# Slot one-hots spread between small operations, and a reordered hand-over from attention to experts

## The chip, the cores and the metric

One core of one Trainium2 chip runs the kernel. The metric is the device time of one execution in microseconds (us). A core has TensorE (PE, matrix products), VectorE (DVE), ScalarE (ACT) and GpSimd (POOL), which run their own instruction streams in order and wait for each other on semaphores, and queues of DMA transfers (those issued by the sync engine are called SP here). SBUF is the on-chip memory, PSUM the banks that TensorE writes.

## What is computed

Two layers over 8 samples of 256 tokens with 256 features: causal cross-attention with 16 heads of 16, then a mixture of 8 experts with two choices per token and a capacity of 512 rows per expert.

```python
x = x + attention(layernorm(x), ctx, ctx)      # scores masked: j < i, or i == j == 0
xt = layernorm(x).reshape(2048, 256)
topv, topi = top_k(softmax(xt @ wg), 2); topv = topv / sum(topv)
flat = one_hot(topi.T, 8).reshape(2 * 2048, 8)
pos = sum((cumsum(flat, 0) - 1) * flat, -1)    # place in the expert's queue; valid if < 512
disp[topi, pos] += xt                          # 8 x 512 x 256
h = relu(disp @ w1 + b1); y = h @ w2 + b2      # 256 -> 1024 -> 256
x = x + sum(gate * y[topi, pos], 1)
```

## The kernel before

The program has two blocks with a barrier of all engines between them: `attention` and `experts`. Every product in float32 is split in a high and a low part (three matmuls).

`attention` is a software pipeline written out by hand: `step(s)` for s = 0 to 8 on each engine (B = 8 samples). For sample s, four groups g of four heads go through scores (`b_scores`, into one set of PSUM banks, `prob_score`), exponential on ScalarE (`exp`, L615, into the buffer `PT[g % 2]`), the causal mask on GpSimd (`mask`, L455 to L457), and the product with the values (`values` on TensorE, L1307 and L1308); ScalarE copies two groups at a time out of PSUM into `OT` (also called `values`, L621). TensorE turns OT (`turn_values`, L1326), VectorE normalises (L902, L904), TensorE turns the result (`turn_last`), ScalarE rounds its high part `aT_hi`, VectorE subtracts to get the low part `aT_lo` (`split_attention`, L863), and the output product follows (`folded_outputs`, L1485; in the last two samples it also makes the router's logits). Rows of sample s are finished in step s + 1, so step 7 scores sample 7, and step 8 finishes it and makes the dispatch.

The dispatch turns the choices into a table of gather indices. Tokens are 16 tiles of 128; the first 14 are "early" (EARLY = 14), the two of the last sample "late". For every early tile and choice (28 in all), VectorE writes a one-hot matrix of the place within a group of 128, `in_slot` (128x128 bf16, L1093, by `early_slots`), while GpSimd and ScalarE write `in_tile` from `eq` (L437, L689); TensorE multiplies them (`early_table`, L1523). The late tiles need the last logits: `last_rows`, the one-hots of the experts (`late_onehot`, L1010), the counts on TensorE (`late_counts`), then `late_places` on VectorE: a chain of small operations (L1034 to L1042) in which `then` makes each wait on a semaphore for the one before it, four slots (L1049) and `late_table` (L1540). `late_tiles` (L428) and `late_gate` (L432) are GpSimd's part. `gather_rows` writes the indices (L1061 to L1064).

On the sync queue, step 8 stores the early gates, the last normalised rows, the late gates (L327) and the last rows of x (L328), and then waits for all of its stores ahead of the barrier. In `experts`, GpSimd gathers four tiles of 128 rows per expert (L1830), TensorE turns them (L1974), ScalarE and VectorE split them into XT_hi and XT_lo (L1868, L1916, two operations of 512 columns each), and TensorE runs layer 1 (L1989) and layer 2 (L2001, L2012). Results are scattered with addition into the output (L1843).

## Time and profile before

| | us |
|---|---|
| median of 3 runs (lowest, highest) | 414.64 (414.23, 418.91) |
| span of the profiled execution | 414.4 |
| PE busy | 363.7 (88%) |
| DVE busy | 293.7 (71%) |
| POOL busy | 213.7 (52%) |
| ACT busy | 189.7 (46%) |

All times in the rows below are of the profiled execution, from the start of its span. A row of a timeline gives start, duration, engine, line of the kernel, operation, output and inputs, shapes and count; what stands in brackets is how long the engine was idle before it, and what ended that. A busy share is an average over stages with different limits, so a change is weighed in its own stage.

### The profile page before, as it was taken

Reading aid. Unit: us, or ns where it says so; the run is one execution under the profiler, and the core shown is the slowest. Engines: PE = TensorE matmul, PEld = TensorE weight load, DVE = VectorE, ACT = ScalarE, POOL = GpSimd, SP = SyncE. Lnnn points to the kernel's source line nnn. Section 1 sums busy time; section 2 is a strip of 40 time slices with the busy share of each in tenths; the row PEclk is TensorE's granted clock in tenths of the full one; section 3 lists DMA queues with packets and bytes.
Section 4 is the critical chain, followed back from the end, with each engine's and each line's share of the span. In section 5 each row is a group of like instructions: output and inputs, shape, how many; then the busy total and the mean of one; then the engine's idle time right before and its main releaser. Section 6 shows DMA issues by size and latency. Waiting matters only on the chain. (4 is left out here: it accounts for less than half of the span.)

```text
span 414.4 us, 8242 instructions
## 1 busy us (share of the span) xinstructions
PE 363.7 (88%) x3024; PEld 314.2 (76%) x3046; DVE 293.7 (71%) x660; ACT 189.7 (46%) x265; POOL 213.7 (52%) x309
## 2 busy tenths in 40 slices
PE   3787889999999999986229999999999999999991
PEld 3666687878887876764118999989898898989891
DVE  6686778788887778768634777776777787776840
ACT  4434557565656566655115245263635244362400
POOL 8669866767676554262274018082644618060622
PEclk9999999999999999995556999999999999999996
DMA  8875816252707073405237019092554719040323
GB/s 208 231 196 170 215 30 171 61 163 72 205 2 202 5 196 125 150 8 165 52 79 278 0 22 279 21 261 58 191 124 137 182 31 276 15 59 2 39 28 37
DMA packets 38333, 49.17 MB, mean 119 GB/s; under 512 B 7154, under 2 KB 34196, under 8 KB 37268
## 3 DMA queue, kind: packets, MB, share of 16 engines
q1 hardware_dynamic: 29652, 34.93, 28.7%
q0 software_dynamic: 6144, 8.33, 10.8%
q10 hardware_dynamic: 2496, 5.38, 4.4%
q8 instruction: 24, 0.39, 0.4%
q14 instruction: 17, 0.14, 0.1%
HBM read 27.60 MB, written 8.41 MB: 87 GB/s over the span
## 5 line engine op out<-in xcount | busy, mean ns | idle before, releaser
L1843 POOL DMA_INDIRECT out_dram<-Y,scatter_idx x32 | 51.3, 1603 | 106.6 <-DVE Y L1958 91.2
L1878 ACT ACTIVATE hr<-ps,b_sb 128x512 f32<-128x512 f32 x64 | 43.2, 687 | 99.8 <-PE ps L1989 63.9
L896 DVE TENSOR_REDUCE nm<-ps 128x2 f32<-128x512 f32 (+1 forms) x96 | 62.6, 682 | 15.0 <-PE ps L1274 13.9
L2001 PE MATMUL ps<-w_hi,h_hi 128*128 128x256 f32 x224 | 63.2, 282 | 0.0
L2001 PE MATMUL ps<-w_lo,h_hi 128*128 128x256 f32 x224 | 62.6, 279 | 0.0
L2001 PE MATMUL ps<-w_hi,h_lo 128*128 128x256 f32 x224 | 62.5, 279 | 0.0
L615 ACT ACTIVATE PT<-ps 128x1536 f32<-128x1536 f32 x32 | 46.5, 1453 | 24.3 <-PE ps L1291 23.7
L1933 DVE CAST h_hi<-hr 128x512 fp32r<-128x512 f32 x60 | 27.2, 453 | 40.1 <-ACT hr L1878 40.0
L1989 PE MATMUL ps<-XT_hi,w_hi 128*128 128x512 f32 x128 | 51.7, 404 | 1.5 <-DVE XT_lo L1916 1.5
L1989 PE MATMUL ps<-XT_hi,w_lo 128*128 128x512 f32 x128 | 51.5, 402 | 0.0
L1989 PE MATMUL ps<-XT_lo,w_hi 128*128 128x512 f32 x128 | 51.4, 401 | 0.0
L2001 PEld LDWEIGHTS ps<-w_hi,h_lo 128*128 128x128 f32 x224 | 42.1, 188 | 1.5
L2001 PEld LDWEIGHTS ps<-w_hi,h_hi 128*128 128x128 f32 x224 | 42.0, 188 | 1.6
L1935 DVE TENSOR_TENSOR h_lo<-hr,h_hi 128x512 fp32r<-128x512 f32 x60 | 41.7, 695 | 2.1
L2001 PEld LDWEIGHTS ps<-w_lo,h_hi 128*128 128x128 f32 x224 | 42.2, 189 | 0.0
L1830 POOL DMA_INDIRECT Xg<-xn_rows,gather_idx x32 | 33.3, 1040 | 13.4 <-issue 9.7
L1989 PEld LDWEIGHTS ps<-XT_lo,w_hi 128*128 128x128 f32 x128 | 24.7, 193 | 5.9
L1989 PEld LDWEIGHTS ps<-XT_hi,w_hi 128*128 128x128 f32 x128 | 24.7, 193 | 5.8 <-issue 1.9
L1989 PEld LDWEIGHTS ps<-XT_hi,w_lo 128*128 128x128 f32 x128 | 24.8, 193 | 3.9
L455 POOL TENSOR_SCALAR_AFFINE_SELECT PT<-PT 128x4 f32<-128x4 f32 x32 | 6.6, 205 | 34.9 <-ACT PT L615 34.8
L1307 PE MATMUL ps<-PT,V 128*32 128x256 f32 x256 | 21.1, 390 | 3.2 <-POOL PT L457 2.0
L1274 PE MATMUL ps<-mask,identb 128*128 128x256 bf16 (+1 forms) x74 | 21.3, 288 | 0.0
(262 smaller groups left out, 889.7 us busy)
## 6 DMA issues: line engine op xcount, KB each, us to landing
raw<-in_L_ffn_w_dram SPq DMA_DIRECT2D x12, 1024.0 KB, 8.2
raw<-in_L_ffn_w_dram ACTq DMA_DIRECT2D x4, 1024.0 KB, 6.0
c_sb<-in_ctx_dram SPq DMA_DIRECT2D x8, 256.0 KB, 3.2
out_dram<-x_all SPq DMA_DIRECT2D x8, 256.0 KB, 3.5
xn_rows<-x2n SPq DMA_DIRECT2D x7, 256.0 KB, 3.2
x_all<-in_x_dram SPq DMA_DIRECT2D x1, 1280.0 KB, 6.2
w_lo<-k_h SPq DMA_DIRECT2D x9, 128.0 KB, 2.9
w_hi<-q_h SPq DMA_DIRECT2D x9, 128.0 KB, 2.9
```

What stands on the lines that cost most here:

```text
L455: pool.affine_select(p0[:, :, 0:1], p0[:, :, 0:1], [[0, HPG], [0, 1]], ALU.is_ge, 0.0, base=0, channel_multiplier=-1)
L615: act.activation(PT[g % 2][:, :], prob_score, ACT.Exp, scale=float(HD) ** -0.5).then_inc(exp_done, 1)
L896: dve.tensor_reduce(nm[:, tile, h:h + count], max_bank[u % 2].rearrange("p (h j) -> p h j", h=count), AX_X, ALU.max, negate=True).then_inc ...
L1274: pe.matmul(diag, identb[:, :], mask1[:, :, :] if tile else mask0[:, :, :], start=False, stop=True, skip_group_check=True).then_inc(a_done, 1)
L1307: pe.matmul(out, V[s % 2][:, 0, h, :], PT[g % 2][:, hh * S:(hh + 1) * S], start=True, stop=False)
L1830: pool.indirect_dma_start(Xg[q][:, j, :], None, xn_rows[:, :], bass.IndirectOffsetOnAxis(ap=gather_idx[:, ST * e + j:ST * e + j + 1], axis ...
L1843: pool.indirect_dma_start(out_rows[:, :], bass.IndirectOffsetOnAxis(ap=scatter_idx[:, ST * e + j:ST * e + j + 1], axis=0), Y[q][:, j, :], ...
L1878: act.activation(hr[c % 2][:, :], h_bank[c % 4], ACT.Relu, bias=b1_sb[q][:, c:c + 1]).then_inc(hr_ready, 1)
L1933: dve.tensor_copy(h_hi_of(e, c), hr[c % 2][:, :]).then_inc(hh_ready, 1)
L1935: dve.tensor_tensor(h_lo_of(e, c), hr[c % 2][:, :], h_hi_of(e, c).bitcast(F32), ALU.subtract).then_inc(hl_ready, 1)
L1989: last = pe.matmul(h_bank[c % 4], w[q][:, k, c, :], a[q][:, k, :], start=(n == 1), stop=(n == 6))
L2001: last = pe.matmul(y_bank[j // 2][:, (j % 2) * D:(j % 2 + 1) * D], a[c % 4][:, j * P:(j + 1) * P], w[q][:, c, :], start=(c == 0 and n == 0 ...
```

## The change

- A third probability buffer for s >= 1, laid over `w_raw`, which is free from sample 1's third group on; `probs(s, g)` picks the buffer, and the waits of `exp` follow.
- Order in step 7. TensorE: the second small router product (`pre_router(1)`) stands behind the second scores, the fourth scores ahead of the second values, `early_counts` ahead of the third values. ScalarE: one copy of the router products instead of two, the fourth exponential ahead of the copy of the first values, the early ratios ahead of the normalised rows, with a wait for the power results. VectorE: `early_gates` at the end of step 7 instead of behind the slots of step 8.
- The 28 early slots, formerly 7 ahead of `aT_lo` and 21 behind it, stand 3 ahead, 9 behind, 4 between the two logit sums, and 12 in `late_places`.
- TensorE runs the first quarter of the early table ahead of `late_counts`. GpSimd writes the last tiles ahead of the last gate.
- The sync queue no longer waits for the stores of x ahead of the barrier; GpSimd waits for them ahead of the first scatter.
- The first expert's rows are turned and split in two pieces: the first three tiles, and the fourth in a bank of its own.

ScalarE in step 7, from the first exponential on (PT and w_raw are probability buffers, pre the router products, OT the values). Before:

```order
L615 ACTIVATE PT<-ps 128x1536
L593 ACTIVATE aT_hi<-ps 128x512
L615 ACTIVATE PT<-ps 128x1536
L590 ACTIVATE pre<-ps 128x16
L615 ACTIVATE PT<-ps 128x1536
L621 ACTIVATE OT<-ps 128x512
L615 ACTIVATE PT<-ps 128x1536
L590 ACTIVATE pre<-ps 128x16
L621 ACTIVATE OT<-ps 128x512
L599 ACTIVATE x2n<-x_all,rs 128x256 x2
L666 ACTIVATE ratio<-dl_all 128x12
L662 ACTIVATE ratio<-dl_all,rs 128x1 x2
```

After:

```order
L621 ACTIVATE PT<-ps 128x1536
L597 ACTIVATE aT_hi<-ps 128x512
L621 ACTIVATE PT<-ps 128x1536
L594 ACTIVATE pre<-ps 128x32
L621 ACTIVATE w_raw<-ps 128x1536
L621 ACTIVATE PT<-ps 128x1536
L627 ACTIVATE OT<-ps 128x512 x2
L673 ACTIVATE ratio<-dl_all 128x12
L668 ACTIVATE ratio<-dl_all,rs 128x1 x2
L603 ACTIVATE x2n<-x_all,rs 128x256 x2
```

The fourth exponential now stands ahead of both copies of values, and the ratios ahead of the rows x2n.

VectorE in step 8 around the low part of the attention (eq is the comparison that the slots follow, x_all the row sums, lg the logits). Before:

```order
L1088 TENSOR_TENSOR eq<-grp,iota_g 128x2x448
L1093 TENSOR_SCALAR in_slot<-iota_s,spart 128x128 x7
L863 TENSOR_TENSOR aT_lo<-ps,aT_hi 128x512
L1093 TENSOR_SCALAR in_slot<-iota_s,spart 128x128 x21
L1068 TENSOR_SCALAR den<-ratio 128x14
L1069 RECIPROCAL gates<-den 128x14
L1071 TENSOR_TENSOR gates<-gates,ratio 128x14
L986 TENSOR_TENSOR x_all<-ps,x_all 128x256
```

After:

```order
L1096 TENSOR_TENSOR eq<-grp,iota_g 128x2x448
L1103 TENSOR_SCALAR in_slot<-iota_s,spart 128x128 x3
L869 TENSOR_TENSOR aT_lo<-ps,aT_hi 128x512
L1103 TENSOR_SCALAR in_slot<-iota_s,spart 128x128 x9
L993 TENSOR_TENSOR x_all<-ps,x_all 128x256
L997 BN_STATS st<-x_all 128x6
L1001 BN_AGGR mv<-st 128x2
L1012 TENSOR_TENSOR lg<-ps,pre 128x8
L1103 TENSOR_SCALAR in_slot<-iota_s,spart 128x128 x4
L1012 TENSOR_TENSOR lg<-ps,pre 128x8
```

Four slots moved from ahead of aT_lo to behind it, and sixteen from behind the low part to after the first logits; the gates (den, gates) left this place.

VectorE in step 8 from the late one-hots on (late_base to late_grp is the chain of places). Before:

```order
L1010 TENSOR_TENSOR late_onehot<-expert_all,iota_e 128x32
L1034 TENSOR_TENSOR late_base<-ps,late_onehot 128x32
L1036 TENSOR_REDUCE late_pos<-late_base 128x4
L1037 TENSOR_SCALAR late_pos<-late_pos 128x2
L1038 TENSOR_SCALAR late_c<-late_pos 128x4
L1040 SCALAR_TENSOR_TENSOR late_c<-late_pos,late_c 128x4 x2
L1041 SCALAR_TENSOR_TENSOR late_grp<-expert_all,late_c 128x4
L1042 SCALAR_TENSOR_TENSOR late_spart<-late_c,late_pos 128x4
```

After:

```order
L1017 TENSOR_TENSOR late_onehot<-expert_all,iota_e 128x32
L1103 TENSOR_SCALAR in_slot<-iota_s,spart 128x128 x2
L1042 TENSOR_TENSOR late_base<-ps,late_onehot 128x32
L1103 TENSOR_SCALAR in_slot<-iota_s,spart 128x128
L1044 TENSOR_REDUCE late_pos<-late_base 128x4
L1103 TENSOR_SCALAR in_slot<-iota_s,spart 128x128 x2
L1045 TENSOR_SCALAR late_pos<-late_pos 128x2
L1103 TENSOR_SCALAR in_slot<-iota_s,spart 128x128
L1046 TENSOR_SCALAR late_c<-late_pos 128x4
L1103 TENSOR_SCALAR in_slot<-iota_s,spart 128x128 x2
L1048 SCALAR_TENSOR_TENSOR late_c<-late_pos,late_c 128x4
L1103 TENSOR_SCALAR in_slot<-iota_s,spart 128x128
```

One or two slots moved behind each operation of the chain, and two ahead of it.

The diff, cut to its core:

```diff
+    PT.append(w_raw[:, :, :, :].rearrange("p n k m -> p (n k m)")[:, 0:HPG * (S + P)])
...
+    def probs(s, g):
+
+        return PT[g % 2] if s == 0 else PT[(GROUPS * (s - 1) + g) % 3]
...
-            sp.wait_ge(x2_stored, 16 * B)
...
+                    late_tiles()
                     late_gate()
-                    late_tiles()
...
+            def copy_pre():
+                act.wait_ge(pre_done, 2)
+                act.activation(pre[:, :, :, :].rearrange("p n t e -> p (n t e)"), ps[:, 1, 0:4 * EXPERTS], ACT.Copy).then_inc(pre_ready, 1)
...
                 act.wait_ge(b_done, GROUPS * s + g + 1)
-                if g >= 2:
+                if s == 0 and g >= 2 or s == 1 and g < 2:
                     act.wait_ge(av_done, GROUPS * s + g - 1)
-                elif not first(s, 1):
-                    act.wait_ge(av_done, GROUPS * (s - 1) + g + 3)
-                act.activation(PT[g % 2][:, :], prob_score, ACT.Exp, scale=float(HD) ** -0.5).then_inc(exp_done, 1)
+                elif s == 1 and g == 2:
+                    act.wait_ge(w_lo_ready, 4)
+                elif s >= 1:
+                    act.wait_ge(av_done, GROUPS * s + g - 2)
+                act.activation(probs(s, g)[:, :], prob_score, ACT.Exp, scale=float(HD) ** -0.5).then_inc(exp_done, 1)
...
+                act.wait_ge(ln2_pow, 4 * (B - 1))
...
                     exp(s, 0)
                     round_attention(s)
                     exp(s, 1)
-                    copy_pre(0)
+                    copy_pre()
                     exp(s, 2)
+                    exp(s, 3)
                     values(s, 0)
-                    exp(s, 3)
-                    copy_pre(1)
                     values(s, 1)
+                    early_ratio()
                     normalise_x2(s)
-                    early_ratio()
                     prefetch(3)
...
-            def then(ins):
+            def then(ins, lo=0, hi=0):
 
                 chain[0] += 1
                 ins.then_inc(chained, 1)
+                early_slots(lo, hi)
                 dve.wait_ge(chained, chain[0])
...
             def late_places():
+                early_slots(16, 18)
                 dve.wait_ge(late_counted, 1)
                 then(dve.tensor_tensor(late_base[:, :, :, :].rearrange("p e k t -> p (e k t)"), late_count.rearrange("p n t -> p (n t)"),
-                                       late_onehot[:, :, :, :].rearrange("p e k t -> p (e k t)"), ALU.mult))
-                then(dve.tensor_reduce(late_pos[:, :, :].rearrange("p k t -> p (k t)"), late_base[:, :, :, :].rearrange("p e k t -> p (k t) e"), AX_X, ALU.add))
-                then(dve.tensor_scalar(late_pos[:, 1, :], late_pos[:, 1, :], -1.0, float(CAP - 1), ALU.mult, ALU.add))
-                then(dve.tensor_scalar(late_c3[:, :, :], late_pos[:, :, :], float(P), None, ALU.is_ge))
+                                       late_onehot[:, :, :, :].rearrange("p e k t -> p (e k t)"), ALU.mult), 18, 19)
+                then(dve.tensor_reduce(late_pos[:, :, :].rearrange("p k t -> p (k t)"), late_base[:, :, :, :].rearrange("p e k t -> p (k t) e"), AX_X, ALU.add), 19, 21)
+                then(dve.tensor_scalar(late_pos[:, 1, :], late_pos[:, 1, :], -1.0, float(CAP - 1), ALU.mult, ALU.add), 21, 22)
+                then(dve.tensor_scalar(late_c3[:, :, :], late_pos[:, :, :], float(P), None, ALU.is_ge), 22, 24)
                 for n in range(2, CAP // P):
-                    then(dve.scalar_tensor_tensor(late_c3[:, :, :], late_pos[:, :, :], float(n * P), late_c3[:, :, :], ALU.is_ge, ALU.add))
-                then(dve.scalar_tensor_tensor(late_grp[:, :, :], expert_all[:, :, EARLY:], float(CAP // P), late_c3[:, :, :], ALU.mult, ALU.add))
+                    then(dve.scalar_tensor_tensor(late_c3[:, :, :], late_pos[:, :, :], float(n * P), late_c3[:, :, :], ALU.is_ge, ALU.add), 22 + n, 23 + n)
+                then(dve.scalar_tensor_tensor(late_grp[:, :, :], expert_all[:, :, EARLY:], float(CAP // P), late_c3[:, :, :], ALU.mult, ALU.add), 26, 28)
...
+            def early_slots(lo, hi):
+
+                for n in range(lo, hi):
+                    k, t = divmod(n, EARLY)
+                    dve.tensor_scalar(in_slot[:, k, t, :], iota_s[:, :], spart[:, k, t:t + 1], None, ALU.is_equal).then_inc(in_slot_ready, 1)
...
+                    early_gates()
                 elif s == B:
                     normalise(s, 0)
                     normalise(s, 1)
                     early_groups()
-                    early_slots(0, 0)
+                    early_slots(0, 3)
                     split_attention(s)
-                    early_slots(0, 1)
-                    early_slots(1, 0)
-                    early_slots(1, 1)
-                    early_gates()
+                    early_slots(3, 12)
                     add_rows(s, 0)
                     sum_logits(s, 0)
+                    early_slots(12, 16)
                     last_rows()
                     late_places()
                     late_gate()
...
+                pe.wait_ge(in_slot_ready, k * EARLY + (n + 1) * EARLY // 2)
...
+                    early_table(0, 0)
                     late_counts()
-                    early_table(0, 0)
...
                     pre_router(0)
                     turn_attention(s)
                     b_scores(s, 1)
+                    pre_router(1)
                     values(s, 0)
                     b_scores(s, 2)
                     folded_outputs(s)
+                    b_scores(s, 3)
                     values(s, 1)
-                    b_scores(s, 3)
+                    early_counts()
                     values(s, 2)
-                    early_counts()
-                    pre_router(1)
                     values(s, 3)
...
+    first_turned = sem("first_turned")
+    fourth_bank = ps[:, 7, 0:2 * P].rearrange("p (k i) -> p k i", k=2)
+    PIECES = [(slice(0, (ST - 1) * P), ps[:, 0:2, 0:(ST - 1) * P]), (slice((ST - 1) * P, CAP), fourth_bank)]
...
                 pool.wait_ge(sidx_ready, 1)
+                if e == 0:
+                    pool.wait_ge(persist["x2_stored"], 16 * (TILES // 2))
...
-            turn_rows(0, 0)
+            for n, (cols, turned) in enumerate(PIECES):
+                act.wait_ge(first_turned if n == 0 else xt_done, 1)
+                act.activation(XT_hi[0][:, :, cols], turned, ACT.Copy).then_inc(xt_hi_ready, 1)
...
+            for n, (cols, turned) in enumerate(PIECES):
+                dve.wait_ge(xt_hi_ready, n + 1)
+                dve.tensor_tensor(XT_lo[0][:, :, cols], turned, XT_hi[0][:, :, cols].bitcast(F32), ALU.subtract).then_inc(xt_lo_ready, 1)
...
                     for k in range(2):
-                        last = pe.transpose(xt_bank[:, k, j * P:(j + 1) * P], Xg[q][:, j, k * P:(k + 1) * P], ident[:, :])
+                        to = fourth_bank[:, k, :] if e == 0 and j == ST - 1 else xt_bank[:, k, j * P:(j + 1) * P]
+                        last = pe.transpose(to, Xg[q][:, j, k * P:(k + 1) * P], ident[:, :])
+                    if e == 0 and j == ST - 2:
+                        last.then_inc(first_turned, 1)
...
-                            pe.wait_ge(xt_lo_ready, 2 * e + k + 1)
+                            pe.wait_ge(xt_lo_ready, 2 * e + k + 1 if e > 0 else 2)
```

## Rows read from the trace of the kernel before

**Rows 1.** Chain that ended last, in order of time: start us, us, what

```profile
217.80 7.20 PE ps L1989 x18
```

**Rows 2.** Windows: stretch, its us, PE, PEld, DVE, ACT, POOL busy (count), PEclk, DMA, GB/s

```profile
200.00:202.00 2.00, 1.30 (x43) 1.25 (x44) 1.54 (x11) 0.65 (x2) 1.49 (x6) 0.50 0.01 4
223.00:224.00 1.00, 1.00 (x4) 0.77 (x3) 0.00 (x0) 0.71 (x2) 0.93 (x1) 0.56 0.90 341
```

**Rows 3.** Timeline of ACT, step 7, exponentials 1 to 3 (the first is 0)

```profile
176.84 1.45 ACT L615 ACTIVATE PT<-ps 128x1536 f32<-128x1536 f32 x1 [0.44 <-PE ps L1291]
...
179.22 1.46 ACT L615 ACTIVATE PT<-ps 128x1536 f32<-128x1536 f32 x1 [0.85 <-PE ps L1291]
...
182.31 1.45 ACT L615 ACTIVATE PT<-ps 128x1536 f32<-128x1536 f32 x1
```

**Rows 4.** Timeline of PE, step 8, first and last of 12 matmuls

```profile
193.97 0.59 PE L1485 MATMUL ps<-wo_hi,aT_hi 128*128 128x264 f32 x1 [3.52 <-DVE aT_lo L863]
...
196.56 0.42 PE L1485 MATMUL ps<-wo_lo,aT_hi 128*128 128x264 f32 x1
```

**Rows 5.** Timeline of DVE, step 8, slots and low part

```profile
190.62 2.70 DVE L1093 TENSOR_SCALAR in_slot<-iota_s,spart 128x128 bf16<-128x128 bf16 x7
193.24 0.68 DVE L863 TENSOR_TENSOR aT_lo<-ps,aT_hi 128x512 fp32r<-128x512 f32 x1
193.84 3.49 DVE L1093 TENSOR_SCALAR in_slot<-iota_s,spart 128x128 bf16<-128x128 bf16 x21
...
197.81 0.42 DVE L986 TENSOR_TENSOR x_all<-ps,x_all 128x256 f32<-128x256 f32 x1
...
198.83 0.22 DVE L1005 TENSOR_TENSOR lg<-ps,pre 128x8 f32<-128x8 f32 x2
```

**Rows 6.** Timelines: one slot alone (us 192.0 to 192.3), and POOL beside it

```profile
191.69 0.98 DVE L1093 TENSOR_SCALAR in_slot<-iota_s,spart 128x128 bf16<-128x128 bf16 x1
...
190.78 1.84 POOL L437 TENSOR_TENSOR Qs<-eq,iota_k 128x448 bf16<-128x448 bf16 x2 [3.67 <-DVE eq L1088]
```

**Rows 7.** Timeline of DVE, step 8, late chain

```profile
200.97 0.19 DVE L1034 TENSOR_TENSOR late_base<-ps,late_onehot 128x32 f32<-128x32 f32 x1 [0.33 <-PE ps L1532]
...
201.44 0.17 DVE L1037 TENSOR_SCALAR late_pos<-late_pos 128x2 f32<-128x2 f32 x1
201.64 0.17 DVE L1038 TENSOR_SCALAR late_c<-late_pos 128x4 f32<-128x4 f32 x1
...
202.44 0.16 DVE L1042 SCALAR_TENSOR_TENSOR late_spart<-late_c,late_pos 128x4 f32<-128x4 f32 x1
202.51 0.28 DVE L1044 TENSOR_TENSOR eq<-late_grp,iota_g 128x128 bf16<-128x128 bf16 x1
```

**Rows 8.** Timeline of POOL, step 8, one power operation and the late tiles

```profile
201.27 0.59 POOL L421 TENSOR_TENSOR rs<-ve,half 128x1 f32<-128x1 f32 x1
...
203.96 0.40 POOL L428 TENSOR_TENSOR late_in_tile<-eq,iota_k 128x128 bf16<-128x128 bf16 x1
```

**Rows 9.** SP's last stores, and DMA issues of 196 to 218 with us to landing

```profile
204.03 0.37 SPq L327 DMA_DIRECT2D xn_rows<-gates  x1
204.44 0.47 SPq L328 DMA_DIRECT2D out_dram<-x_all  x1
...
out_dram<-x_all SPq DMA_DIRECT2D x1, 256.0 KB, 2.2
...
xn_rows<-gates SPq DMA_DIRECT2D x1, 2.0 KB, 1.6
```

**Rows 10.** Timelines of PE, ACT and DVE, the first expert's rows

```profile
214.25 0.69 PE L1974 MATMUL ps<-ident,Xg 128*128 128x128 f32 x2 [0.50 <-DMA Xg<-xn_rows,gather_idx]
215.60 0.69 PE L1974 MATMUL ps<-ident,Xg 128*128 128x128 f32 x2 [0.67 <-DMA Xg<-xn_rows,gather_idx]
...
216.33 1.08 ACT L1868 ACTIVATE XT_hi<-ps 128x512 fp32r<-128x512 f32 x2 [13.09 <-PE ps L1974]
...
216.96 1.29 DVE L1916 TENSOR_TENSOR XT_lo<-ps,XT_hi 128x512 fp32r<-128x512 f32 x2 [6.98 <-ACT XT_hi L1868]
```

More of the change, by code:

```diff
@@ L1089, in early_groups @@
                                   iota_g[:, :].unsqueeze(1).unsqueeze(1).broadcast_to([P, TOPK, EARLY, SLOTS]), ALU.is_equal).then_inc(eq_ready, 1)
-            def early_slots(k, n):
-                for t in range(n * EARLY // 2, (n + 1) * EARLY // 2):
-                    last = dve.tensor_scalar(in_slot[:, k, t, :], iota_s[:, :], spart[:, k, t:t + 1], None, ALU.is_equal)
-                last.then_inc(in_slot_ready, 1)
+            def early_slots(lo, hi):
+                for n in range(lo, hi):
+                    k, t = divmod(n, EARLY)
+                    dve.tensor_scalar(in_slot[:, k, t, :], iota_s[:, :], spart[:, k, t:t + 1], None, ALU.is_equal).then_inc(in_slot_ready, 1)
             def split_context(s):
@@ L1306, in values @@
                     out = value_bank[VW * hh:VW * hh + VW, (g % 2) * S:(g % 2) * S + S]
-                    pe.matmul(out, V[s % 2][:, 0, h, :], PT[g % 2][:, hh * S:(hh + 1) * S], start=True, stop=False)
-                    last = pe.matmul(out[:, P:S], V[s % 2][:, 1, h, :], PT[g % 2][:, HPG * S + hh * P:HPG * S + (hh + 1) * P],
+                    pe.matmul(out, V[s % 2][:, 0, h, :], probs(s, g)[:, hh * S:(hh + 1) * S], start=True, stop=False)
+                    last = pe.matmul(out[:, P:S], V[s % 2][:, 1, h, :], probs(s, g)[:, HPG * S + hh * P:HPG * S + (hh + 1) * P],
                                      start=False, stop=True)
@@ L2083, in program @@
             "started": sem("started"),
+            "x2_stored": sem("x2_stored"),
         }
```

17 lines of the change are left out of this document (5 added, 12 removed).

## Prediction

> **What bounds the kernel now.** I read three views. The chain of waits followed back from the end, in time order, gives the large shape [rows 1]: from 217.80 us on, the second half (the experts) is TensorE without a pause, so nothing is gained there except by starting it earlier. Ahead of that start lies the dispatch: the last attention sample, the routing tables, the barrier between the two blocks, the first gather. The windows view shows TensorE's granted clock there [rows 2]: at its lower level (1.2 GHz, half of 2.4) in the dispatch, and until about 223.9 us (a mean of 0.56 over 223 to 224), so the first 6.1 us of expert work run at half rate. Third come the engine timelines of 176 to 218 us, where each term below is read. The sum is a lead at 217.80: every us taken out of the path to that matmul comes off the span.
>
> **1. Third probability buffer and order of the last sample (s = 7).** Exponentials 1 to 2 start 2.38 us apart (176.84 to 179.22), 2 to 3 are 3.09 us apart (to 182.31) [rows 3]. 2.38 is the pace set by one score bank: exponential, then next scores, then next exponential. The extra 0.71 is there because TensorE does values(1) ahead of scores(3) (the buffer that exponential 3 writes is read by values(1)), and ScalarE copies values 0 ahead of exponential 3. Both orders change, so exponential 3 starts 0.71 earlier, and what follows (mask, last values, turn, normalise) with it: **-0.71**. The moved second small router product (8 matmuls) lands where TensorE waits for the first mask; I cost it at nothing. If it overran that wait, it would delay scores(2) by its overrun and take at most this term. In the steps before s = 7 TensorE runs values(g) ahead of scores(g+2) as before, so the third buffer frees nothing there: 0. The ratios now wait for the power results, and early_gates (three operations; 197.81 - 193.84 - 21 x 0.163 = 0.55 us with their gaps [rows 5]) runs ahead of the normalisation. The normalisation waits for TensorE's transposes anyway; if the ratios are late this cover is gone and up to 0.55 comes back.
>
> **2. Fewer slots ahead of the attention's low part.** VectorE is in order, and seven in_slot operations stand ahead of aT_lo: 190.62 to 193.24 [rows 5]. TensorE then starts the last output product at 193.97, after 3.52 us of idle [rows 4]. An unobstructed slot costs 0.163 us (21 span 3.49, the last one's tail included). Seven would be 1.14, but they took 2.62: two of them last about 0.98 [rows 6], while GpSimd runs the two L437 products. Now three stand ahead. The first goes through, the second and third are still the two that sit out GpSimd, so only four plain ones go: 4 x 0.163 = **-0.65**. (Dividing 2.62 by seven would wrongly give -1.5.)
>
> **3. Behind aT_lo.** Before: 21 slots, the gates, row add and statistics, first logits at 198.83, the second about 0.12 later (the two span 0.22): 198.95 - 193.24 = 5.71 us [rows 5]. After: 0.60 for aT_lo, nine slots 1.47 (at 2.07), then a wait for the first half of the output product. TensorE's 12 matmuls run 193.97 to 196.56, 0.235 apart [rows 4]; six are 1.41, so with the 0.73 start and some 0.36 of completion the half is there at 2.5. Row add to first logits 1.02 (197.81 to 198.83), logits 0.12, four slots 0.65: second logits at 4.29. **-1.42**. Without that wait it would be -1.85.
>
> **4. Twelve slots in the late chain.** Two lie in the 0.33 us that VectorE waits for late_counts [rows 7]: 0. Ten follow the small dependent operations, one or two behind each. Dependent operations stand 0.20 apart (201.44, 201.64), independent ones 0.07 (202.44, 202.51) [rows 7], so a gap of about 0.13 can be filled, and the slots cost 0.163 each. Four steps with one slot: 4 x (0.07 + 0.163 - 0.20) = 0.13, three with two: 3 x (0.07 + 0.326 - 0.20) = 0.59; about 0.05 more for irregular gaps: **+0.77**. Upper bound, nothing filled: 10 x 0.163 = 1.63. Lower bound: 0.6. This takes the row of small pairs; the bound by the nearest other row, slots blocked at 0.98, is a rival. The Trainium skill ("VectorE: DVE Perf Modes", section on the DRAIN) says that the next operation starts only when the pipeline of the last is empty and that chaining without semaphores saves nothing. The 0.07 against 0.20 here speaks against it; by that rule the sum would have 1.63 here.
>
> **5. Last tiles ahead of the last gate, last store off the barrier.** Today GpSimd's late_in_tile runs at 203.96 although its input is done at about 202.8, since it stood behind the gate [rows 8]; the table product follows at 204.4. It now starts at once, beside the four late slots, which may then sit out its 0.40. But the table stops deciding: today the barrier waits for the output store, issued 204.44 and landed 2.2 later, 206.64. Next in line is the late gates' store, issued 204.03 and landed 1.6 later, 205.63 [rows 9]. With the slots up to 0.40 behind, the gates and their store slip by as much, to 206.0. Gain 206.64 - 206.0 = **-0.64** (bounds: 0 if the small store takes 2.2 too, -1.0 if nothing slips). The store that left the barrier is waited for by GpSimd ahead of the first scatter, over 20 us later: nothing. TensorE's first early table ahead of late_counts runs while it waits for late_onehot: nothing.
>
> **6. First rows in two pieces.** Today: last transposes 215.60 to 216.29, XT_hi from 216.33, XT_lo from 216.96, matmul 217.80 [rows 10]. Now three of the four gathered tiles are turned by 214.25 + 0.69 = 214.94. ScalarE's first piece has 768 columns: above half of the pair of 512 (1.08) and below one of 1536 (1.45 [rows 3]), about 0.82, to 215.8; VectorE's first piece, above half of its pair (1.29), about 0.9, to 216.7; ScalarE's second piece, 256 columns, 216.33 + 0.4; VectorE's second piece 0.42 (the row add's size [rows 5]) from 216.75, to 217.2; matmul 0.15 behind: 217.32. **-0.48** (0 to -0.6). Both low pieces are now awaited ahead of the first matmul, where the first sufficed; that is counted.
>
> **Sum:** -0.71 - 0.65 - 1.42 + 0.77 - 0.64 - 0.48 = -3.13. The profiled execution spans 414.4, so 411.3; the runs' median is 0.24 above that span, so **411.5 us**.
>
> **Rivals.**
> (a) The slots hide nothing or are held up somewhat by GpSimd's power operations: 10 x 0.163 in step 4 gives 412.4, part of a block more 413.4. For it: VectorE's slots were held by GpSimd once [rows 6]. Against: small VectorE operations at 201.44 and 201.64 kept their pace beside a GpSimd pow of 0.59 [rows 7, 8].
> (b) The barrier step pays nothing, because the gates' store lands as late as the output store did, and the pieces pay half: +0.64 + 0.24, 412.4. For it: both are stores on the same queue.
> (c) The clock. It was low for 6.08 us of expert work. If an earlier or denser start lets it rise half way through, 3 us at half rate turn full and 1.5 us more go: 410.0. It can go against me the same way, if the clock falls sooner under the new order of s = 7. Nothing in the rows says which.
> (d) Slower: the port. If every GpSimd operation of both power groups holds the slots beside it (GpSimd is busy 1.49 of the 2 us from 200 to 202 with one group and the edges of the other [rows 2], so about 2.9 for both with their gaps), the late chain pays 2.9 beyond step 4 and the unfilled 0.86: 411.5 + 3.8 = 415.3. It decides from 3.1 us of blocking on. Against: again [rows 7, 8]. (The Trainium skill, "SBUF — State Buffer", section "SBUF: two separate sides", says that VectorE in its two-port modes and GpSimd take a shared port pair under an exclusive lock for a whole instruction, the loser blocking. The trace agrees at the two slots of 0.98; for the tiny operations it does not show it.)
>
> **Chances.** Forecast as summed, 410.7 to 412.3: 0.57. (a) 0.18. (b) 0.08. (c) 0.11. (d) 0.04. The last 0.02 is for something unseen. The range takes in (a), (b) and (c): 410.0 to 413.4. 2% of 414.64 is 8.3 us, which is also about what is counted as a difference here; nothing in the sum comes near it, so within 2%: 0.97, faster 0.015, slower 0.015.
>
> **What would show it.** Step 1: four exponentials of the last sample 2.38 apart. Step 2: aT_lo starts 1.36 earlier than 193.24, behind three slots of which two last near 1 us. Step 3: a short VectorE idle ahead of the row add. Step 4: late_onehot to the late eq takes 2.8 instead of 2.0; slots there at 0.16 to 0.25, not 0.5. Step 5: VectorE of the second block resumes about 0.6 after the late gates' store lands. Step 6: first expert matmul 1.0 behind the end of the last transposes instead of 1.5. The first expert matmul should start near 214.7. The forecast is wrong if the clock rises much sooner or later than 6.1 us after the first expert matmul, or if slots beside GpSimd's power operations take 0.4 and more.

## The result, and the profile after

| | before | changed |
|---|---|---|
| median of 14 runs (lowest, highest), us | 416.89 (414.18, 418.98) | 412.40 (410.58, 415.29) |
| ratio to before, 95% interval | | 0.9916 [0.9892, 0.9939] |
| span of the profiled execution, us | 414.4 | 410.6 |

The change makes the kernel 0.8% faster, 3.5 us by the ratio (the two medians are 4.5 us apart). That is within 2%, and inside the range of 410.0 to 413.4, though 0.1 us above the narrower 410.7 to 412.3 in which the sum alone was expected.

Single executions of either kernel spread over 4 to 5 us, more than any one part of the change is worth. So the traces are read by one measure beside the times: **D**, from the start of step 7's first exponential to the first expert matmul. Each kernel has one trace. In the runs below, pieces of D that an edit doesn't touch repeat to 0.05 us where the clock is the same, but from the first gather to the first matmul they take 9.27 to 9.38 us, so a difference of D below 0.15 says nothing. The rows for D's two ends, and between them the exponentials of step 7, which answer to [rows 3]. Timeline of ScalarE in the changed kernel:

```profile
175.10 1.45 ACT L621 ACTIVATE PT<-ps 128x1536 f32<-128x1536 f32 x1
...
177.48 1.45 ACT L621 ACTIVATE PT<-ps 128x1536 f32<-128x1536 f32 x1 [0.44 <-PE ps L1299]
...
179.90 1.45 ACT L621 ACTIVATE w_raw<-ps 128x1536 f32<-128x1536 f32 x1 [0.88 <-PE ps L1299]
182.28 1.46 ACT L621 ACTIVATE PT<-ps 128x1536 f32<-128x1536 f32 x1 [0.93 <-PE ps L1299]
```

They stand 2.38, 2.42 and 2.38 apart; the 3.09 is gone. Behind them TensorE turns the values; its row in the kernel before, and in the changed kernel:

```profile
186.99 1.97 PE L1326 MATMUL ps<-ident,OT 128*128 128x128 f32 x8 [0.74 <-ACT OT L621]
```

```profile
187.04 1.09 PE L1334 MATMUL ps<-ident,OT 128*128 128x128 f32 x8 [0.74 <-ACT OT L627]
```

The chain that ended last now has the expert matmuls from 215.16 on, as 217.80 in [rows 1]:

```profile
205.79 1.98 POOL Xg L1839
209.32 2.79 DMA Xg<-xn_rows,gather_idx
213.72 1.30 DVE XT_lo L1977 x2
215.16 6.02 PE ps L2007 x18
```

D fell from 43.34 (174.46 to 217.80) to 40.06 (175.10 to 215.16): by 3.28. VectorE of the changed kernel, for [rows 5] and [rows 7]:

```profile
187.95 0.17 DVE L1076 TENSOR_SCALAR den<-ratio 128x14 f32<-128x14 f32 x1 [0.62 <-ACT ratio L668]
...
188.53 0.25 DVE L908 RECIPROCAL rec<-ps 128x16 f32<-128x16 f32 x1
...
190.78 2.05 DVE L1103 TENSOR_SCALAR in_slot<-iota_s,spart 128x128 bf16<-128x128 bf16 x3
192.75 0.68 DVE L869 TENSOR_TENSOR aT_lo<-ps,aT_hi 128x512 fp32r<-128x512 f32 x1
193.35 1.54 DVE L1103 TENSOR_SCALAR in_slot<-iota_s,spart 128x128 bf16<-128x128 bf16 x9
195.21 0.42 DVE L993 TENSOR_TENSOR x_all<-ps,x_all 128x256 f32<-128x256 f32 x1 [0.32 <-PE ps L1491]
...
196.94 0.16 DVE L1012 TENSOR_TENSOR lg<-ps,pre 128x8 f32<-128x8 f32 x1
...
198.51 0.16 DVE L1017 TENSOR_TENSOR late_onehot<-expert_all,iota_e 128x32 bf16<-128x32 f32 x1
...
199.38 0.41 DVE L1103 TENSOR_SCALAR in_slot<-iota_s,spart 128x128 bf16<-128x128 bf16 x2
...
201.27 0.29 DVE L1052 TENSOR_TENSOR eq<-late_grp,iota_g 128x128 bf16<-128x128 bf16 x1
201.47 0.96 DVE L1057 TENSOR_SCALAR in_slot<-iota_s,late_spart 128x128 bf16<-128x128 bf16 x4
```

Three slots still take 2.05 us; the row add now waits 0.32 for TensorE; the late chain, 2.02 before (200.49 to 202.51), is 2.76 long (198.51 to 201.27), with two of its slots in 0.41 beside a power operation of GpSimd. The barrier's stores, sync queue, for [rows 9], and GpSimd's operations:

```profile
203.01 0.37 SPq L332 DMA_DIRECT2D xn_rows<-gates  x1
203.42 0.47 SPq L333 DMA_DIRECT2D out_dram<-x_all  x1
```

```profile
199.30 0.60 POOL L425 TENSOR_TENSOR rs<-ve,half 128x1 f32<-128x1 f32 x1
...
201.64 0.42 POOL L432 TENSOR_TENSOR late_in_tile<-eq,iota_k 128x128 bf16<-128x128 bf16 x1 [1.47 <-DVE eq L1052]
```

And the clock, which [rows 2] showed at 0.56 over 223 to 224 (windows view of the changed kernel, columns as there):

```profile
188.00:190.00 2.00, 0.65 (x5) 0.28 (x4) 1.86 (x8) 0.83 (x2) 0.00 (x0) 1.00 0.66 188
218.00:219.00 1.00, 1.00 (x5) 0.79 (x4) 0.12 (x1) 0.69 (x1) 0.93 (x1) 0.68 1.12 467
219.00:220.00 1.00, 1.00 (x6) 0.82 (x5) 0.96 (x2) 0.18 (x1) 0.69 (x2) 1.00 0.94 386
```

TensorE was at the upper level until after 191 us and again from 218.6, 3.5 us behind the first expert matmul instead of 6.1. From the first expert matmul to the last of layer 2 it took 186.65 us instead of 187.82. The span's 3.8 is therefore: -3.28 in D, -1.17 in the expert stretch by the clock, +0.64 ahead of step 7 (175.10 against 174.46), where the order of the operations is the old one and only the third buffer is new. In this execution that stretch had a spell at the lower clock, and step 0's first exponential came 1.70 later than in the kernel before (38.85 against 37.15). But the run with the slots put back had a like spell and began step 7 at 174.51, so the 0.64 isn't tied to it. From the middle of the changed kernel's spell, same view:

```profile
22.00:24.00 2.00, 2.00 (x11) 2.00 (x10) 1.09 (x2) 0.00 (x0) 0.76 (x2) 0.50 0.90 230
```

### The profile page after: what moved, and what is told of

The parts are those of the page before. It is cut to its first block, busy times and chain, and to the rows that moved or that the text cites. A ratio compares the mean times of both kernels' runs of the same rounds, so it can differ in the third digit from the quotient of the medians.

```text
span 410.6 us, 8263 instructions
## 1 busy us (share of the span) xinstructions
PE 364.0 (89%) x3046; PEld 313.0 (76%) x3046; DVE 293.4 (71%) x660; ACT 189.4 (46%) x264; POOL 214.1 (52%) x309
## 4 chain that ended last, share of the span: by engine, by line
PE 46%; DMA 1%; POOL 1%; issue 1%; DVE 1%; POOLq 0%; ACT 0%; DVEq 0%
PE ps L2007 22%; PE ps L2019 19%; PE ps L2030 3%; PE ps L1990 2%; DMA Xg<-xn_rows,gather_idx 1%; POOL Xg L1839 1%; POOLq L1809 0%; DVE XT_lo L1977 0%; ACT XT_hi L1898 0%; DVE Yb L1960 0%; DVE Y L1962 0%; POOLq L1854 0%; DVEq L44 0%; POOLq L44 0%; POOLq L272 0%
## 5 line engine op out<-in xcount | busy, mean ns | idle before, releaser
L621 ACT ACTIVATE PT<-ps 128x1536 f32<-128x1536 f32 x23 | 33.4, 1453 | 17.8 <-PE ps L1299 17.3
L1282 PE MATMUL ps<-mask,identb 128*128 128x256 bf16 (+1 forms) x96 | 30.0, 312 | 0.0
L1923 DVE TENSOR_TENSOR w_lo<-raw,w_hi 128x1024 fp32r<-128x1024 f32 x16 | 19.5, 1222 | 0.0
L1990 PE MATMUL ps<-ident,Xg 128*128 128x128 f32 x64 | 10.0, 294 | 8.4 <-DMA Xg<-xn_rows,gather_idx 8.4
```

The source lines that it names most:

```text
L621: act.activation(probs(s, g)[:, :], prob_score, ACT.Exp, scale=float(HD) ** -0.5).then_inc(exp_done, 1)
L1282: pe.matmul(diag, identb[:, :], mask1[:, :, :] if tile else mask0[:, :, :], start=False, stop=True, skip_group_check=True).then_inc(a_done, 1)
L1923: dve.tensor_tensor(w2_lo[q][:, 4 * k:4 * k + 4], raw2[q][:, 4 * k:4 * k + 4], w2_hi[q][:, 4 * k:4 * k + 4].bitcast(F32), ALU.subtract).th ...
L1990: last = pe.transpose(to, Xg[q][:, j, k * P:(k + 1) * P], ident[:, :])
```

## Four parts put back, one at a time

Each kernel below is the changed kernel with one edit.

**The order of step 7.**

```diff
                     exp(s, 2)
-                    exp(s, 3)
                     values(s, 0)
+                    exp(s, 3)
...
                     folded_outputs(s)
-                    b_scores(s, 3)
                     values(s, 1)
+                    b_scores(s, 3)
```

> The changed kernel with one thing put back: in step 7 TensorE runs the second values ahead of the fourth scores, and ScalarE copies the first values ahead of the fourth exponential, as before. Measure: D, from the start of step 7's first exponential to the first expert matmul; it was 43.34 us before (174.46 to 217.80) and is 40.06 in the changed kernel (175.10 to 215.16). Theory (the sum): the last two exponentials stand 3.09 apart again instead of 2.38, and the chain behind them moves with it, so D grows by 0.67, to 40.7. Rival: the early gates decide. In the changed kernel VectorE sits idle 0.62 ahead of them, waiting for the ratios, and the ratios wait for the power results behind the last mask, so they move with the exponential too (D 40.7 as well, by the same way); but if the normalisation is held by something that does not move, D stays at 40.1. Time: 0.1 to 0.7 us above the changed kernel.

Measured: the last two exponentials 3.09 apart again, D 40.58, ratio 0.9943 [0.9914, 0.9972].

```profile
182.63 1.45 ACT L621 ACTIVATE PT<-ps 128x1536 f32<-128x1536 f32 x1
```

The part is worth 0.5 to 0.7. The third buffer was still there, so the buffer without the orders gives nothing in the spacing. The two orders were put back together and not one by one: the fourth scores ended at 182.59, 0.04 ahead of the exponential, so TensorE's order is enough for the pace, but ScalarE's copy ended at 182.52, nearly as late. The early gates' wait moved along: the first reciprocal stood 2.15 behind the last copy of values, as in the changed kernel (2.14).

**The slots.**

```diff
-                    early_slots(0, 3)
+                    early_slots(0, 7)
...
-                    early_slots(3, 12)
+                    early_slots(7, 28)
...
-                    early_slots(12, 16)
...
-                early_slots(16, 18)
...
-                early_slots(lo, hi)
```

> The changed kernel with the slots put back: 7 ahead of the low part of the attention, 21 behind it, none among the later small operations. Theory (the sum, with the sizes read in the changed kernel): +0.65 ahead of the low part, +1.52 less the gates' 0.55 (they stay in step 7) behind it, -0.74 in the late chain, so D 40.06 + 0.88 = 40.9. By the terms of the forecast it is +0.65 + 0.87 - 0.77 = +0.75. Rival: the late chain gets no shorter without slots (the gaps could not be filled): late one-hots to late comparison stays 2.76 us instead of going back to 2.02, and D is 41.7. Second rival: a slot costs more in the chain than alone, then D falls. The seven slots ahead should again hold two that last about 0.98 beside GpSimd's products.

Measured: D 42.30, ratio 0.9963 [0.9932, 0.9994]. 1.55 of the 2.24 more lies ahead of the slots: the exponentials stood 2.38, 3.65 and 2.55 apart, since in this execution the clock was at its lower level in the middle of step 7, beside busy matmuls. In its windows view:

```profile
178.00:180.00 2.00, 2.00 (x22) 1.19 (x15) 0.00 (x0) 0.43 (x2) 1.42 (x3) 0.50 0.01 4
```

The slots' own stretch, in its timeline of VectorE:

```profile
191.73 2.69 DVE L1101 TENSOR_SCALAR in_slot<-iota_s,spart 128x128 bf16<-128x128 bf16 x7
194.35 0.68 DVE L869 TENSOR_TENSOR aT_lo<-ps,aT_hi 128x512 fp32r<-128x512 f32 x1
194.95 3.49 DVE L1101 TENSOR_SCALAR in_slot<-iota_s,spart 128x128 bf16<-128x128 bf16 x21
```

The late chain, in the same timeline:

```profile
201.03 0.15 DVE L1016 TENSOR_TENSOR late_onehot<-expert_all,iota_e 128x32 bf16<-128x32 f32 x1
203.03 0.28 DVE L1050 TENSOR_TENSOR eq<-late_grp,iota_g 128x128 bf16<-128x128 bf16 x1
```

From the first reciprocal to aT_lo 4.86 us instead of 4.22 (+0.64), from there to the second logits 5.13 (the two from 199.36, 0.12 apart) instead of 4.19 (+0.94), and the late chain 2.00 instead of 2.76 (-0.76): +0.8 in sum, near the 0.88 expected. The chain did get shorter without slots, so the rival falls: the slots cost 0.76 there. Two of the twelve fill VectorE's wait for the counts; the ten in the chain cost 0.076 each, against 0.163 alone.

**The last store back ahead of the barrier.**

```diff
             sp.wait_ge(x2n_stored, 16 * (B + 2))
+            sp.wait_ge(x2_stored, 16 * B)
```

> The changed kernel with the sync queue waiting for the stores of x ahead of the barrier again. Theory: the store of x is issued 0.41 behind the late gates' store (203.01 and 203.42) and takes 2.2 to land instead of 1.6, so the barrier opens 1.0 later: VectorE of the second block resumes 2.2 + 0.5 behind that issue, D 41.05. Rival: the barrier was held by the index operations (they end at 203.7) and a fixed cost of 1.3: then the store's landing at 205.6 matters less and D grows by 0.5 or less.

Measured: late comparison to first gather 5.69 instead of 4.52, D 41.14, ratio 0.9949 [0.9924, 0.9974]. Timelines of VectorE and GpSimd:

```profile
201.93 0.29 DVE L1053 TENSOR_TENSOR eq<-late_grp,iota_g 128x128 bf16<-128x128 bf16 x1
...
206.85 0.18 DVE L1913 TENSOR_SCALAR choice<-choice 128x32 f32<-128x32 f32 x1 [2.47 <-PEq L272]
```

```profile
207.62 1.96 POOL L1840 DMA_INDIRECT Xg<-xn_rows,gather_idx  x1 [3.98 <-POOLq L272]
```

This one wait is worth 1.17, more than any other of the parts put back, and the rival (0.5 or less) falls. VectorE of the second block resumed 2.77 behind the issue of the store of x (204.08), which landed in 2.2.

**One piece.** ScalarE and VectorE run `turn_rows(0, 0)` again, all four tiles go to `xt_bank`, and each half of layer 1 waits for its own low part.

> The changed kernel with the first expert's rows turned and split in one go again (two operations of 512 columns on ScalarE and on VectorE, the fourth tile in the common banks). Theory: end of the last transposes to first matmul goes from 1.07 back to 1.51 us, D 40.5. Rival: nothing, because the fourth gather sets the start and the rest is hidden: D 40.06. After these four, the parts put back add up: 0.67 + 0.88 + 1.0 + 0.44 = 3.0 of the 3.28 by which D fell.

Measured: TensorE idle 1.50 between the last transpose and the first matmul instead of 1.07, D 40.41, ratio 0.9929 [0.9900, 0.9957]. Its row in TensorE's timeline:

```profile
215.44 0.77 PE L2003 MATMUL ps<-XT_hi,w_hi 128*128 128x512 f32 x1 [1.50 <-DVE XT_lo L1927]
```

**GpSimd's late tiles behind the late gate** (one execution, 415.82 us, with two spells at the lower clock ahead of step 7): the two calls change places.

> The changed kernel with GpSimd's late tiles behind the late gate again. Theory: the table product moves back (late comparison to table 1.31 to about 1.9 us), but the late gates' store is issued at the same distance or a little sooner (1.74, or 1.5 if the four slots are no longer held by the tiles), and the barrier opens by that store: late comparison to first gather 4.52, or 4.3. So the reorder of these two is worth nothing by itself or costs 0.2. Rival: the table decides; then it grows by 0.6, to 5.1.

Measured: the table product 1.90 behind the comparison instead of 1.31, the gates' store 1.51 instead of 1.74, the first gather 4.38 instead of 4.52, D 39.87. The first gather stands at 4.50 to 4.55 in every other run that leaves this part alone, so the 0.14 is real. The table does not decide, and putting the tiles first even costs 0.14: they hold up VectorE's four late slots (0.96 in the changed kernel, 0.74 here):

```profile
205.12 0.74 DVE L1057 TENSOR_SCALAR in_slot<-iota_s,late_spart 128x128 bf16<-128x128 bf16 x4
```

## What the changed kernel leaves

The ratios of the first four kernels here, and of the one with more matmuls, have intervals that overlap with the changed kernel's [0.9892, 0.9939]. The times don't tell them apart from it; the traces do.

**The gates later.**

```diff
                     early_numbers()
-                    early_gates()
...
                     early_slots(3, 12)
+                    early_gates()
```

> The changed kernel with the early gates moved from the end of step 7 to behind the nine slots of step 8. In the changed kernel VectorE waits 0.62 for the ratios and then spends 0.58 on the gates; TensorE had turned the first values by about 187.7 us and the normalisation began at 188.53. Theory: the cover named in the forecast (TensorE's transposes) was gone, since TensorE ran them at the upper clock in 1.09 us instead of 1.97. Then the normalisation begins about 0.8 earlier (last copy of values to first reciprocal 1.3 instead of 2.14), the gates take over the 0.32 wait ahead of the row add and 0.25 more, and D falls by 0.5, to 39.5. If the clock is at its lower level there again, the transposes take 1.97, nothing is gained and D rises by 0.25. Rival: gates at the end of step 7 cost nothing, D 40.3 in either case.

Measured: D 39.50, ratio 0.9884 [0.9824, 0.9943]. D fell by 0.56, as expected. The expert stretch was 187.61 in this execution, so the span is the changed kernel's again (410.6). The normalisation began 1.41 behind the last copy of values instead of 2.14, and waited for TensorE:

```profile
187.34 0.26 DVE L908 RECIPROCAL rec<-ps 128x16 f32<-128x16 f32 x1 [0.45 <-PE ps L1334]
```

So in the changed kernel the early gates' wait for the ratios lay on the path.

**One slot ahead of the low part.**

```diff
-                    early_slots(0, 3)
+                    early_slots(0, 1)
                     split_attention(s)
-                    early_slots(3, 12)
+                    early_slots(1, 12)
```

> The changed kernel with one slot ahead of the attention's low part instead of three, eleven behind it instead of nine. Theory (GpSimd holds the slots): the first slot is free, the next two last about 0.98 each beside GpSimd's two products. With one slot ahead, the low part starts when ScalarE's high part is done, about 1.2 behind the start of the slots (190.99 against 190.78 + 0.2), so 1.7 sooner than now; the two held slots stand behind it, and the part of GpSimd's 1.84 that the low part (0.6) covers is won. Eleven slots behind then take about 1.1 held and 1.6 plain, and the output product's first half is ready before they are done. D falls by 0.5 to 0.9, to 39.2 to 39.6. Rival (a slot there is slow for another reason, for instance ScalarE's or the DMA's traffic): slots last 0.98 in the same place in time whatever GpSimd does, or the low part itself is stretched beyond 0.7: D stays at 40.

Measured: D 39.12, ratio 0.9897 [0.9844, 0.9949]. D fell by 0.94, a little more than the 0.5 to 0.9 expected. Timelines of VectorE, with one slot of the eleven by itself, and of GpSimd:

```profile
190.81 0.25 DVE L1103 TENSOR_SCALAR in_slot<-iota_s,spart 128x128 bf16<-128x128 bf16 x1
191.19 0.69 DVE L869 TENSOR_TENSOR aT_lo<-ps,aT_hi 128x512 fp32r<-128x512 f32 x1
191.80 2.56 DVE L1103 TENSOR_SCALAR in_slot<-iota_s,spart 128x128 bf16<-128x128 bf16 x11
...
191.96 0.94 DVE L1103 TENSOR_SCALAR in_slot<-iota_s,spart 128x128 bf16<-128x128 bf16 x1
```

```profile
190.97 1.87 POOL L441 TENSOR_TENSOR Qs<-eq,iota_k 128x448 bf16<-128x448 bf16 x2 [3.77 <-DVE eq L1096]
```

The low part (0.69, as ever) ran at full speed beside GpSimd; the slots did not: eleven took 2.56 where about 1.9 would be plain, and one of them lasted 0.94. The other held slot is gone, because the low part stood in its place.

**The comparison ahead of the normalisation.**

```diff
                     early_numbers()
-                    early_gates()
+                    early_groups()
...
-                    early_groups()
-                    early_slots(0, 3)
+                    early_slots(0, 5)
                     split_attention(s)
-                    early_slots(3, 12)
+                    early_gates()
+                    early_slots(5, 12)
```

> The changed kernel with the early comparison (eq) moved ahead of the normalisation, into the place where VectorE waits for the ratios; the early gates go behind the low part, five slots ahead of it. Theory: GpSimd's two products (1.84 us) then start a good microsecond ahead of the slots and are over soon after the first of them; the slots take 0.163 each, at most one is held, and the low part starts when the high part is ready, about 1.9 sooner than in the changed kernel relative to the last copy of values. D falls by 1.3 to 1.9, to 38.2 to 38.8. Rival: the comparison (1.0 us) pushes the normalisation back by as much as it wins: D 39.8 or more. Rival two: slots stay slow (0.98) although GpSimd is done, then the lock is not the reason.

Measured: D 38.32, ratio 0.9884 [0.9823, 0.9945]. GpSimd's products, and the slots, the first also by itself:

```profile
189.03 1.84 POOL L441 TENSOR_TENSOR Qs<-eq,iota_k 128x448 bf16<-128x448 bf16 x2 [1.37 <-DVE eq L1096]
```

```profile
190.12 1.45 DVE L1103 TENSOR_SCALAR in_slot<-iota_s,spart 128x128 bf16<-128x128 bf16 x5
190.12 0.80 DVE L1103 TENSOR_SCALAR in_slot<-iota_s,spart 128x128 bf16<-128x128 bf16 x1
...
191.49 0.68 DVE L869 TENSOR_TENSOR aT_lo<-ps,aT_hi 128x512 fp32r<-128x512 f32 x1
```

GpSimd is done at 190.87. The first slot is held until then and ends at 190.92, the next start 0.16 apart, and the five take 1.37 from the first to the low part, where two held ones would make it about 2.3 (2.62 for seven before, less two plain ones). The held time moved with GpSimd, so GpSimd is what holds them. The low part starts 2.62 behind the first reciprocal instead of 4.22. D is 1.74 lower than in the changed kernel; the gates moved later are 0.56 of that by the run above, so about 1.2 (a difference of two runs) is left for GpSimd's earlier start and the slots that go with it.

**Keeping TensorE busy while it waits for the gather.** First with few matmuls, then with more; their output is overwritten by the first expert matmul.

```diff
+    WARM = (10, 3, 3, 3, 4)        # (9, 1, 1, 1) in the first of the two
...
+            def busy(count):
+                for _ in range(count):
+                    pe.matmul(h_bank[0], tri[:, :], in_slot[:, :, :, :].rearrange("p k t i -> p (k t i)")[:, 0:512], start=True, stop=True)
...
                 for j in range(ST):
+                    if e == 0:
+                        busy(WARM[j])
                     pe.wait_ge(gathered[q][j], 16 * (it + 1))
...
             turn_rows(0, 0, 0)
+            busy(WARM[ST])
```

> The changed kernel with twelve more matmuls of 512 bfloat16 columns on TensorE, nine while it waits for the first gathered rows and one ahead of each further wait; their output is overwritten. TensorE's granted clock was at the lower level for 6.1 us of expert work before and for 3.5 us in the changed kernel, and the stretch from the first expert matmul to the last layer-2 matmul was 187.82 and 186.65 us. Theory: the clock stays low because TensorE does nothing from 203 to 209.6; with work there it rises before the expert stage, and that stretch shrinks to about 185 us (1.7 less than the changed kernel). D stays at 40.1, or falls as the transposes get faster (4 x 0.69 at the lower level). Rival: twelve matmuls are too little, the clock rises at the same distance behind the first expert matmul: 186.6 to 188 as before.

Measured: D 39.98, expert stretch 186.42, ratio 0.9918 [0.9883, 0.9954], no gain. The clock rose and fell back ahead of the expert stage:

```profile
209.00:210.00 1.00, 0.60 (x3) 0.04 (x1) 0.00 (x0) 0.00 (x0) 0.93 (x1) 0.94 0.51 128
212.00:213.00 1.00, 0.44 (x3) 0.06 (x1) 0.00 (x0) 0.00 (x0) 0.70 (x2) 0.76 0.30 95
213.00:214.00 1.00, 0.99 (x3) 0.42 (x3) 0.00 (x0) 0.26 (x1) 0.69 (x2) 0.50 0.48 132
```

> Twelve matmuls did raise the clock (1.0 from 209.1 us, the second gather's time), but with one between two gathered tiles TensorE was busy less than half of the time from 210 to 213, and the clock was back at its lower level at 212.9; the expert stretch took 186.42 us, no less than without. Here: ten ahead of the first tile, three ahead of each further one, four behind the last transposes. Theory: the clock stays at the upper level into the expert matmuls, and the stretch from the first expert matmul to the last layer-2 matmul takes 184.8 us (187.82 less 6.1 / 2, or 186.65 less 3.5 / 2), so 1.6 to 3 below the others. D at 39.9 to 40.2, or up to 0.3 more where the clock is still low when the tiles come. Rival: what raised the clock is not the extra matmuls but the moment, and the stretch stays between 186.4 and 187.8.

Measured: median 410.74 (4 runs), ratio 0.9851 [0.9798, 0.9903]; the expert stretch 185.06 us, D 39.48. Of the 0.58 less in D, 0.29 lies from the last transposes on, which now run at the upper level too. The other 0.30 lies from the low part to the second logits, ahead of the added matmuls: in this execution the clock was still high there (0.95 over 194 to 196), which the edit has no part in. TensorE's timeline, with the first expert matmul at 0.47 where it was 0.77:

```profile
215.04 0.44 PE L1997 MATMUL ps<-ident,Xg 128*128 128x128 f32 x2 [0.27 <-DMA Xg<-xn_rows,gather_idx]
215.32 1.03 PE L1986 MATMUL ps<-in_slot,tri 128*128 128x512 bf16 x4
216.51 0.47 PE L2014 MATMUL ps<-XT_hi,w_hi 128*128 128x512 f32 x1 [0.16 <-DVE XT_lo L1978]
```

The expert stretch follows the time that the clock stays low in it. Over all thirteen profiles that time (estimated from windows of 1 us) and the stretch are: none and 185.06 (two kernels), 3.2 to 3.5 and 186.42 to 186.65 (four), 3.9 to 4.0 and 186.65 to 186.73 (two), 4.6 to 5.3 and 187.19 to 187.28 (three), 6.0 to 6.1 and 187.61 to 187.82 (two).

**Both findings together.** The comparison early, the gates late, and the busy matmuls (10, 3, 3, 3, 4).

> The two findings together: the early comparison ahead of the normalisation, five slots ahead of the low part and the early gates behind it, and the extra matmuls (10, 3, 3, 3, 4). Expected: D 38.3 as with the comparison alone, the expert stretch 184.8, so 3.5 us below the changed kernel's profile (1.7 from D, 1.8 from the clock), a ratio to the kernel before of 0.983 to 0.985 instead of 0.992. Rival: the gains don't add, because TensorE's extra matmuls keep the clock up only in some executions: ratio 0.986 to 0.989.

Measured: median 409.05 (408.46 to 411.55, 7 runs), ratio 0.9815 [0.9776, 0.9854]. That is a little better than the 0.983 to 0.985 expected, and its interval lies wholly below the changed kernel's. D 37.87, expert stretch 185.06: the two add up in the trace. D is 2.19 below the changed kernel's, 1.74 from the comparison and about 0.4 from the upper clock, in the last transposes and in part in the output product. The profiled execution was the slowest of the seven (span 409.8), with a lower-clock spell near 22 to 27 us that the edits do not touch.

## Why the prediction was right or wrong, point by point

- **Step 1 (third buffer and order), -0.71:** measured 0.67 in the spacing, 0.52 in D when undone. The missing 0.04 lies between exponentials 1 and 2 (2.42 instead of 2.38), where the second router product, costed at nothing, was put in. The cover that the step named for the early gates, "TensorE's transposes", was gone. The ratios came so late that VectorE stood 0.62 us waiting for them, and the clock was still at the upper level (1.00 over 188 to 190), so that the eight transposes took 1.09 instead of 1.97. From the last copy of values to the first reciprocal it took 2.14 instead of 1.87. This is the step that failed. The 0.55 that the text had kept ready for it is the right size: moving the gates took 0.56 off D. Against the kernel before only part of that shows, because its normalisation waited for slow transposes: +0.27 here, -0.17 within the normalisation, +0.09 from the last exponential to the last copy.
- **Step 2 (four slots), -0.65:** 0.64 to 0.65. The two held slots stayed, as read from [rows 6]. But aT_lo, counted from step 7's first exponential, started 1.13 sooner and not 1.36; the rest is step 1's.
- **Step 3 (behind the low part), -1.42:** 5.71 became 4.19, 1.52; the wait ahead of the row add was 0.32 where I had reckoned 0.43.
- **Step 4 (late chain), +0.77:** 2.02 became 2.76, +0.74, and -0.76 when undone. The filling of gaps is shown. By the rule that I set against it (the Trainium skill, "VectorE: DVE Perf Modes", the section on the DRAIN) the ten slots in the chain would have cost 1.63; the measured 0.76 decides. The same section of the Trainium skill says that a next operation that is not held starts earlier, and the trace agrees with that: slots of 0.24 us start 0.16 apart.
- **Step 5 (barrier), -0.64:** too small. From the late comparison to the first gather 5.47 became 4.52, 0.95. The store's wait alone is worth 1.17; 0.22 of it goes, as the tiles hold the four slots (0.96 against 0.74), where I had let them slip by 0.40. With the store gone, the tiles ahead of the gate still cost 0.14.
- **Step 6 (two pieces), -0.48:** 0.44.
- **The sum:** D fell by 3.28 where -3.13 was said. The steps as measured give 0.67 + 0.65 + 1.52 - 0.74 + 0.95 + 0.44 = 3.49, the stretch from the last exponential to the slots took back the 0.19 named under step 1, and 0.02 is left over. So the sum came out near in part because steps 3 and 5 gained more than said, where the early gates lost. The first expert matmul is at 215.16, not at 214.7, since the profiled execution lost 0.64 ahead of step 7.
- **From the span to the median, +0.24:** wrong. With 14 runs the median of before is 416.89, not 414.64, and a run's time is 1.8 above its span (412.38 beside 410.6). 411.3 + 1.8 would have been 413.1. D's extra 0.15 and the clock's 1.17 in the expert stretch take it down, the 0.64 ahead of step 7 brings it up, to 412.4. That the time fell into the range is in part luck, since these misses were opposite. 412.4 is also the number of rivals (a) and (b), but it came by neither.
- **Rival (a):** did not come: chain slots kept 0.16 to 0.25 beside power operations (two in 0.41 from 199.38, beside the 0.60 from 199.30). **Rival (b):** did not come: the gates' store landed in 1.6 again, and the pieces paid nearly in full. **Rival (c):** came in part: 3.5 us at the lower level instead of 6.1, worth 1.17. But in the kernels without the busy matmuls the low time is anything from 3.2 to 6.1 us, and the stretch from 186.5 to 187.8, in no order that follows the edits, so no run ties this gain to the change. **Rival (d):** is excluded by the same rows as (a). The exclusive lock of "SBUF — State Buffer" (the Trainium skill, section "SBUF: two separate sides") agrees with the trace for GpSimd's 0.9 us products and its 0.42 us tiles, which hold slots; for its power operations on one or two columns no hold is seen, and there the measurement decides.

## What to carry to other kernels

In an in-order chain of small dependent operations independent work of the same engine costs 0.08 us a piece instead of 0.16 here, but first ask what stands beside it: seven slots ahead of a critical operation were slow because of GpSimd, and moving GpSimd's work earlier, with the gates later, paid 1.7 us in D. A barrier takes on the slowest store ahead of it, so move each wait to the first reader (1.17 us here). And where TensorE waits for a gather ahead of a dense stage, matmuls that nobody needs took 1.6 us off the stage (186.65 to 185.06), where they went on until it began; few of them gave nothing. The traces of two kernels show it; in the times only the kernel with both findings stands clear of the changed one.

## What was not expected

- The clock fell where all thirteen kernels run the same code and TensorE is at work. Spells at the lower level came between 20 and 28 us in nine of the thirteen profiles, the unedited changed kernel among them, between 33 and 45 us in three, and once within the busy step 7 (1.4 us lost). The first exponential of step 0 stood at 37.15 to 38.02 us in the four profiles without a spell between 20 and 28, and at 38.24 to 42.09 in the nine. By step 7 most of that was gone or mixed with other differences. Why some executions have spells and others not was not tried, and stays open.
- Cover is a matter of the clock. With the kernel before's distance at 1.2 GHz (1.87 from the last copy to the first reciprocal), gates that end 2.14 behind that copy would stand out by 0.27 (an estimate; no run has them there at that level). At 2.4 GHz the distance is 1.41, and they stood out by 0.73.
- The small early gates' store (14 KB) took 7.5 us to land in the changed kernel against 4.4; nothing waited for it. Issued at 189.77 it stands beside a load of weights (1 MB, issued 187.45, landed in 5.5) and a store of x; issued 3 us later, at 192.76 in the kernel with the comparison early, it took 4.5. Which of the two neighbours slows it was not tried.
